# Fewer waits in the TensorE program of a transformer block's attention part, one core

### What does this kernel compute?

```python
    h = _layernorm(x, axis=-1) * (1 + ca) + sa
    x = x + ga * _L0_attn_ref(h, w_qkv, b_qkv, w_out, b_out)
    h = _layernorm(x, axis=-1) * (1 + cb) + sb
    x = x + gb * _L0_ffn_ref(h, w_gate, w_up, w_down)
...
    # in _L0_attn_ref
    q_prime = jax.nn.elu(q) + 1.0
    k_prime = jax.nn.elu(k) + 1.0
    kv_cumsum = jnp.cumsum(jnp.einsum('bhtd,bhte->bhtde', k_prime, v), axis=2)
    context = jnp.einsum('bhtd,bhtde->bhte', q_prime, kv_cumsum)
    norm = jnp.einsum('bhtd,bhtd->bht', q_prime, jnp.cumsum(k_prime, axis=2))
    out = context / (norm[..., None] + EPS)
    return out @ w_out.T + b_out
```

### What does the change do?

Waits on TensorE are dropped or narrowed to the chunks where no other wait covers them: the wait for q/k in qk_product and scores, for the masked scores and the context rows in from_state, for the values in attend, and for the context rows in turn_ctx. No matmul, tile or order of work changes. Outside the first chunk and the last block, each of these places is left with at most one wait ahead of a matmul.

```diff
--- before.py
+++ after.py
@@ -1043,7 +1043,7 @@
             def qk_product(b, g, s):
 
                 n = 2 * KC * b + 2 * g + s
-                if n >= 2:
+                if b == 0 and n >= 2:
                     pe.wait_ge(qk_ready, n - 1)
                 for d in range(3 * KC):
                     k, q = d // 3, d % 3
@@ -1075,7 +1075,8 @@
             def scores(m):
 
                 b, c = divmod(m, NT)
-                pe.wait_ge(qk_ready, 2 * KC * (b + 1))
+                if m == 0:
+                    pe.wait_ge(qk_ready, 2 * KC)
                 here = slice(c * CH, (c + 1) * CH)
                 for g in range(KC):
                     for j in range(HG):
@@ -1088,10 +1089,10 @@
             def from_state(m):
 
                 b, c = divmod(m, NT)
-                pe.wait_ge(masked_ready, HG * m + HG)
-                if m > 0:
+                if m == 0:
+                    pe.wait_ge(masked_ready, HG)
+                else:
                     pe.wait_ge(state_ready, m)
-                    pe.wait_ge(ctx_ready, m)
                 for g in range(KC):
                     to = state_bank[:, own] if g == KC - 1 else ctx_bank[:, g * GV:(g + 1) * GV]
                     pe.matmul(to, qk[b % 2][:, g, 0, c * CH:(c + 1) * CH], state[:, g],
@@ -1121,7 +1122,11 @@
 
             def attend(m):
 
-                pe.wait_ge(v_ready, m + 1)
+                b = m // NT
+                if m == 0:
+                    pe.wait_ge(v_ready, NT)
+                elif b == NB - 1:
+                    pe.wait_ge(v_ready, m + 1)
                 from_state(m)
                 own_context(m)
                 if m < NC - 1:
@@ -1129,17 +1134,13 @@
                     add_to_state(m)
                     if m >= 1:
                         pe.wait_ge(x1_ready, m)
-                    later = values_chunk(m)
-                    if m == 0:
-                        pe.wait_ge(v_ready, NT)
-                    elif later is not None and m < NC - NT:
-                        pe.wait_ge(v_ready, later + 1)
                     scores(m + 1)
 
             def turn_ctx(chunk, to_bank):
-                pe.wait_ge(ctx_ready, chunk + 1)
                 if chunk < NC - 1:
                     pe.wait_ge(masked_ready, HG * chunk + HG + 1)
+                else:
+                    pe.wait_ge(ctx_ready, NC)
                 for k in range(KC):
                     last = pe.transpose(to_bank[:, k * P:(k + 1) * P], ctx_rows[:, k * P:(k + 1) * P], ident[:])
                 last.then_inc(ctx_turned, 1)
```

### What did one profiled run look like?

How to read it: one execution, slowest core, us unless ns; L and a number is a source line. 1 busy time by engine, 2 the same in 40 slices (tenths; PEclk the granted TensorE clock), 3 DMA queues, 4 the chain that set the end, 5 groups by cost and what they waited for, 6 DMA issues and landing times.

```text
span 2221.1 us, 48823 instructions
## 1 busy us (share of the span) xinstructions
PE 2117.5 (95%) x21230; PEld 1763.6 (79%) x21230; DVE 1166.4 (53%) x2387; ACT 610.1 (27%) x993; POOL 300.9 (14%) x283
## 2 busy tenths in 40 slices
PE   5899999999988899999889999999999999999998
PEld 4678888777777778888778888888888888888887
DVE  5666666655555556667544444344444343443443
ACT  4343332333223322333112222222222222222221
POOL 1622222221221122220100000000000000000000
PEclk9899999999999999999999999999999999999999
DMA  6332223222122123222230111100111100111100
GB/s 247 120 116 88 86 76 98 88 83 65 59 88 83 60 64 98 89 79 66 98 114 1 39 39 38 38 29 9 38 38 38 38 17 21 38 38 38 38 7 33
DMA packets 64760, 140.76 MB, mean 63 GB/s; under 512 B 8656, under 2 KB 8656, under 8 KB 62416
## 3 DMA queue, kind: packets, MB, share of 16 engines
q1 hardware_dynamic: 61984, 128.80, 17.7%
q0 software_dynamic: 2608, 9.44, 1.2%
HBM read 104.60 MB, written 33.62 MB: 62 GB/s over the span
## 4 chain that ended last, share of the span: by engine, by line
PE 92%; issue 3%; DVE 3%; ACT 2%; DMA 0%; DVEq 0%; SPq 0%; ACTq 0%
PE bank L1244 31%; PE bank L1056 16%; PE bank L1253 16%; PE bank L1065 8%; PE bank L1153 8%; PE bank L1083 3%; PE bank L1107 3%; PE bank L1097 2%; PE bank L1144 1%; PE bank L1232 1%; PE bank L1072 1%; PE bank L1116 1%; ACT hh L547 1%; ACT hf L546 0%; DVE products L821 0%
## 5 line engine op out<-in xcount | busy, mean ns | idle before, releaser
L974 DVE TENSOR_TENSOR hid<-bank,sil 128x512 f32<-128x512 f32 x192 | 132.8, 692 | 585.1 <-ACT sil L652 585.1
L652 ACT ACTIVATE sil<-bank 128x512 f32<-128x512 f32 x192 | 114.8, 598 | 780.0 <-PE bank L1244 780.0
L1244 PE MATMUL bank<-g_h,wg 128*128 128x512 f32 x768 | 300.3, 391 | 1.0 <-issue 1.0
L1253 PE MATMUL bank<-wd,hid_h 128*128 128x512 f32 x768 | 300.2, 391 | 0.2 <-DVE hid_l L979 0.2
L1253 PE MATMUL bank<-wd,hid_l 128*128 128x512 f32 x768 | 299.0, 389 | 0.0
L1244 PE MATMUL bank<-g_l,wg 128*128 128x512 f32 x768 | 298.9, 389 | 0.0
L1244 PE MATMUL bank<-g_l,wu 128*128 128x512 f32 x768 | 298.8, 389 | 0.0
L1244 PE MATMUL bank<-g_h,wu 128*128 128x512 f32 x768 | 298.8, 389 | 0.0
L555 ACT ACTIVATE e_part<-bank,neg_bqk_cols 128x512 f32<-128x512 f32 x128 | 88.2, 689 | 595.9 <-PE bank L1056 595.9
L1056 PE MATMUL bank<-hh,wqk_h 128*128 128x512 f32 x512 | 223.5, 437 | 15.9 <-DVE hl L700 9.4
L1056 PE MATMUL bank<-hl,wqk_h 128*128 128x512 f32 x512 | 208.9, 408 | 1.1 <-issue 1.1
(11 more groups left out here) (130 smaller groups left out, 3323.4 us busy)
## 6 DMA issues: line engine op xcount, KB each, us to landing
xb<-in_x SPq DMA_DIRECT2D x16, 1024.0 KB, 7.2
xres<-in_x SPq DMA_DIRECT2D x64, 256.0 KB, 2.7
x_dram<-xres SPq DMA_DIRECT2D x64, 256.0 KB, 2.3
x1b<-x_dram SPq DMA_DIRECT2D x16, 1024.0 KB, 7.2
xt<-in_x_t SPq DMA_DIRECT2D x15, 1024.0 KB, 5.6
out_x<-y SPq DMA_DIRECT2D x15, 1024.0 KB, 5.0
piece<-in_w_ffn SPq DMA_DIRECT2D x32, 288.0 KB, 3.0
mr_rows<-stats_dram SPq DMA_DIRECT2D x15, 512.0 KB, 4.6
```

Of the source, the lines that this page charges most:

```text
L652: act.activation(sil[:, k % 2], bank[4 + 2 * (k % 2)][:], ACT.Silu, scale=W_SCALE)\
L974: dve.tensor_tensor(hid[:, k % 2], bank[5 + 2 * (k % 2)][:], sil[:, k % 2], ALU.mult)\
L1244: last = pe.matmul(bank[4 + 2 * (kf % 2) + s][:], w[:, k, kf * P:(kf + 1) * P], halves(g_hl[parity][half][:, k]), start=(k == 0 and half = ...
L1253: last = pe.matmul(bank[t][:], halves(hid_x[:, kf % 4, t * P:(t + 1) * P]), w_down[:, kf], start=(kf == 0 and half == 0), stop=(kf == KF - ...
```

### How fast was the old version?

| | us |
|---|---|
| median of 3 runs | 2219.45 (2219.38 to 2220.91) |
| profiled execution, its own time | 2222.79 |
| its span in the profile | 2221.1 |

### What did the forecast say?

TensorE was taken to bound the attention part, stalling on late program text. A gain of 60.8 us, less a little for the last block, gave 2219.45 - 59 = 2160 us, range 2152 to 2181.

### What happened to the run time?

Run time went down by 3.0%.

| | before | after |
|---|---|---|
| median, us | 2220.18 (2219.38 to 2224.36, 4 runs) | 2154.91 (2154.28 to 2155.9, 4 runs) |
| ratio to before | | 0.9703, 95% interval 0.9686 to 0.972 |
| span of the profiled execution, us | 2221.1 | 2152.6 |

What follows compares the result with a forecast made beforehand.

Steps and rivals of the forecast that it cites:

- The bound: Attention part: TensorE is the bound; its idle 33.0 us before scores and 18.1 us before state products is program arriving too late.
- The drift: Attention chunks: the stall point moves 40 matmuls earlier from 503 to 851 us, about four instructions in each of 19 chunks.
- The place where it is frozen: Chunks of exactly 512 instructions: the stall point stands still near its place in chunk 1, where chunks are clean, 15.6 us.
- The rival path of the forecast: Point frozen where it stalls: all of some 60 chunks lose 2.3 us, 138 us, about 2297 us; chance of slower 0.06.
- the forecast's 2.3 us a chunk: Loss of a stalled attention chunk, 60.8 / 26 = 2.3 us, which the rival charges to some 60 chunks.
- The size: 26 chunks from 383.20 to 850.94 us take 467.7 us, clean 406.9 us, so 60.8 us go.
- The term taken off for them: Last block: its shorter chunks move the stall point again, so "a little" is taken off the 60.8 us gain.
- More than the idle time: Stalled attention chunks: the 60.8 us gain exceeds the idle time itself, since the clock falls with the stalls, 0.94 in one stretch.

### Why was the prediction right?

The cause of the gain, stated outright: TensorE's program comes in pieces of 256 instructions, and where a whole piece lies well inside the small matmuls of a chunk, they use it up before the next has come. Before, a chunk of 516 or 517 instructions let the ends of the pieces drift through the chunk, and TensorE stalled 33 times on them in the attention part, 27 of them in the 27 chunks from 383 to 851 us; with 512 they stay where it is clean. Adding 4 or 5 wait instructions to each chunk of the changed kernel, none of them one of the dropped waits, brought 2154.91 us back to 2216.13 us, against 2221.03 us for the kernel before beside it; and 160 wait instructions at the very start, which leave every chunk as it is, made it 2346.18 us, with a 2.4 us stall at the same matmul in 55 chunks.

The traces show the pieces directly. Counted through all of TensorE's recorded instructions in program order (matmuls, weight loads, waits and the rest), each of the 187 text stalls in the attention parts of the six traces has the same place in that count modulo 256, within two records: in the kernels before and after, in the three with waits ahead and in the one with waits in each chunk. That place is the end of a piece. And ahead of each of them the last 16 KB packet of program text had landed 1.0 to 1.6 us before TensorE went on. For the stall of the kernel before that ends at 503.26 us, TensorE's rows, and the program text that began to move between 500.80 and 501.00 us (packets, MB, share):

```profile
500.71 0.94 PE L1083 MATMUL bank<-qk 32*128 32x128 f32 x20
503.26 0.71 PE L1083 MATMUL bank<-qk 32*128 32x128 f32 x12 [1.61 <-issue]
...
q8 instruction: 1, 0.02, 29.2%
```

TensorE had passed the end before this one at 499.66 us, the packet began at 500.88 us, and TensorE went on at 503.26 us: 3.6 us from one end to the text behind the next, while 256 instructions of small matmuls were done in 2.0 us. In the changed kernel the two pieces of a chunk take 10.7 and 4.9 us (ends at 238.76, 249.49 and 254.36 us), both longer than that, and nothing stalls.

- **The bound.** The forecast took TensorE for the bound of the attention part and its idle time named "issue" for missing program text. That held: between two turnings of the context 28 chunks apart TensorE was busy for all of 436.86 us after, and for 458.43 of 502.03 us before. From 200 to 900 us the changed kernel moved 89 pieces of text on the queue for instructions, one in 7.9 us, which is half a chunk of 15.6 us; the queue's 2.29 MB in 140 pieces on the page before are 16.4 KB each. The Trainium skill's "Advanced Engine Details and Errata", under "ISA Cache", gives a cache line as 16 KB, or 256 instructions, and the trace agrees.
- **The drift.** Before, the stall moved from 12 scores left at 503 us to 20 state products left at 851 us, 40 matmuls in 19 chunks, which was read as about four instructions a chunk. The instruction counts of the pages, 48823 and 48559, give 264 fewer in about 60 chunks, 4.4 each, and 266 added waits reproduced stalls and time. So what was worth 65 us was a count of instructions, and not the time of any wait.
- **The place where it is frozen.** The forecast took the clean place of chunk 1 from the clean chunks before 383 us. In the changed kernel no stall for text stands between 71 and 997 us, and the end of a piece in each chunk from the second on has 20 of the chunk's own context products behind it, near the 23 of that place in the second chunk of the kernel before. That this was the decisive step, and not a formality, the run with 160 instructions ahead shows: its chunks are the same, and it is 191 us slower than the changed kernel. The rival path of the forecast, a point frozen at a bad place, put at about 2297 us, is real; 110 instructions ahead give 2280.44 us. How much such a place costs depends on the place: the forecast's 2.3 us a chunk was an average over the drift, and at the place with 5 state products left it is 3.57 us.
- **The size.** 60.8 us were taken for 26 chunks from 383 to 851 us, and about 2 us were taken off for the last block: 2160 us, and 2154.91 us were measured. The turning of the context, which stands once in each chunk, shows where the rest is. Between 353 and 855 us of the kernel before, 65.2 us went, a few more than 60.8. First, the two stall rows that bounded the stretch stand at different places in their chunks (the second one 55 matmuls earlier: 20 state products, 32 scores and 3 q/k products, by their rows some 2.2 us), so that 26 whole chunks were 469.9 us and not 467.7 us. Second, the forecast took 15.65 us for a clean chunk though its own rows gave 15.60 us, as the changed kernel has (436.86 us for 28), which is 1.3 us for 26 chunks. The last 0.9 us or so were lost in the chunks just outside. The last chunks gave nothing back: from there to the feed-forward part the gain rose from 65.8 to 68.5 us, with the stalls there a little shorter (1.77 + 0.85 + 4.27 + 1.64 = 8.5 us before, 0.40 + 0.25 + 4.75 + 1.64 = 7.0 us after). The term taken off for them was of the wrong sign, and small. It lay inside the range, but the forecast had it only as "a little", without a working.
- **More than the idle time.** The forecast took whole chunk times and not the idle rows alone. It was right to. The 28 chunks from 353 to 855 us before and from 353 to 789 us after (us, busy of PE, PEld, DVE, ACT, POOL, clock, DMA share, GB/s):

```profile
353.19:855.22 502.03, 458.43 (x7170) 383.45 (x7169) 290.91 (x653) 143.85 (x224) 115.70 (x105) 0.97 0.24 76
352.55:789.41 436.86, 436.86 (x7170) 369.58 (x7169) 290.17 (x653) 143.97 (x224) 116.40 (x106) 1.00 0.28 87
```

Of the 65.2 us, 502.03 - 458.43 = 43.6 us were idle time, and 458.43 - 436.86 = 21.6 us were more busy time for the same 7170 matmuls. Part of that is the clock. Behind eight of the 27 stalls, of 1.5 to 2.6 us, the granted clock falls to its half level: matmuls of 512 columns then start 0.43 us apart instead of 0.23 us, and last 0.63 us in the rows instead of 0.39 us. In this stretch the trace before has the clock at half for 27.3 us in all, and the trace after for none, so the clock accounts for 13.7 us at most, an estimate that takes TensorE for busy in all of them. The other 8 us or so I put down to each stall's own edge, a small matmul whose row is 0.2 us long where otherwise the next begins 0.01 us later; that is argued and not shown by a run of its own.

The kernel before, behind a stall of 1.61 us that ends at 503.26 us, in its timeline, and the window with its clock, 0.72 of full speed on average:

```profile
506.85 0.63 PE L1056 MATMUL bank<-hh,wqk_l 128*128 128x512 f32 x1
507.28 0.63 PE L1056 MATMUL bank<-hh,wqk_h 128*128 128x512 f32 x1
...
503.00:509.00 6.00, 5.74 (x29) 4.61 (x29) 3.56 (x8) 0.46 (x1) 1.29 (x1) 0.72 0.23 80
```

The Trainium skill's "TensorE: Matmul & The Clock Gate", in the part on the HAM clock gate under "Wait — 56ns, not 53.3ns?", has successive matmuls of 512 columns start 426.7 ns apart at 1.2 GHz and 215.7 ns apart at 2.4 GHz. The slow rows here, 0.43 us apart, agree with the first; the fast ones, 0.23 us apart, lie a little above the second.

### What carries over to other kernels?

Where an engine with a long unrolled program shows idle time that the profile calls "issue", look at where it stands from one iteration to the next. If it moves by a fixed number of instructions, or stands at the same one each time, suspect the program text, and count the instructions from one stall to the next: here it was a multiple of 256, and the iteration's length modulo 256 decided which iterations paid. A period that divides evenly freezes the point, for better or worse: in this kernel 0 or 60 instructions ahead of the loop gave 2154.91 and 2149.54 us, 110 and 160 gave 2280.44 and 2346.18 us, so after any later edit ahead of these chunks or in them, look again at where the ends of the pieces fall. A wait that is implied by another costs nothing by itself (0.06 us for some 65 of them), but it is an instruction of the program.

### What of the hardware was not expected

- A piece is asked for late. For the 23 stalls of the kernel before that end between 383 and 766 us, the packet began 0.7 to 1.6 us after TensorE had passed the end before, and TensorE went on 3.2 to 4.0 us after it. It is not that no more fits: the feed-forward loop, 1252 recorded TensorE instructions an iteration, almost five pieces, ran its six iterations from 1336 to 2141 us of the kernel before without one piece moved between 1325 and 2150 us. In the unrolled part the next piece still began to move only about where the one before ended.
- The size of the stall depends on its place, which in part follows from the point before. With 5 state products left it was 2.39 us on average (131.7 us in 55), with 12 scores left 1.55 us (85.5 us in 55). In the kernel before it sank to 0.59 us when it had moved on to 20 state products left, and then vanished; there the end before lies at the front of the small matmuls, and the packet began 0.5 us before TensorE's matmuls had come to it (848.53 against 849.07 us). I take it that the part of TensorE that reads the text was ahead of the matmuls there, behind the long ones of 512 columns; no run varies that alone.
- The longest text stall, 4.75 us (4.27 us before), stands in one of the last chunks, which has no q/k products, and both kernels have it. Its packet began 4.2 us after TensorE had passed the end before (3.7 us before the change), where it is 0.7 to 1.6 us in those 23; why it began so late is open. With 60 instructions ahead the longest is 2.5 us. That run's span is 7.5 us shorter than the changed kernel's (2145.1 against 2152.6 us): 2.6 us of it are there at the first turning of the context (93.41 against 96.01 us), and most of the rest comes in these last chunks.
